# Head 0's split-precision products ordered by terms, and a new order of turns, normalising and evictions in the front of a transformer layer

**Trace summary.** One profiled execution on the slowest core, in us unless ns is written; L12 is line 12 of the kernel. 1 busy time (PEld: TensorE's weight loads), 2 busy tenths in 40 slices (PEclk: granted clock), 3 DMA queues, 4 the chain that ended last, 5 costly groups with the idle time before them and its releaser, 6 DMA issues.

```text
span 289.5 us, 5275 instructions; the slowest of 8 cores (288.8 to 289.5 us)
## 1 busy us (share of the span) xinstructions
PE 282.1 (97%) x1776; PEld 255.6 (88%) x1776; DVE 217.3 (75%) x445; ACT 185.9 (64%) x363; POOL 186.3 (64%) x155
## 2 busy tenths in 40 slices
PE   7999999999999999999999999999999999999995
PEld 7888888888988898999989898999898999899994
DVE  5868798786876868786878687777878686576873
ACT  2347597959595666766766757576665756584552
POOL 3603858583829698796969696979789726481200
PEclk9999999999999999999999999999999999999998
DMA  7841746858655345456545354665252514300002
GB/s 169 253 132 37 178 114 157 223 138 218 159 133 121 98 115 128 118 128 196 158 103 140 83 123 156 150 162 126 72 130 70 132 46 105 80 2 1 0 2 72
DMA packets 19658, 34.23 MB, mean 118 GB/s; under 512 B 4592, under 2 KB 6640, under 8 KB 19632
## 3 DMA queue, kind: packets, MB, share of 16 engines
q1 hardware_dynamic: 19248, 32.92, 44.4%
q0 software_dynamic: 384, 0.98, 1.4%
HBM read 13.70 MB, written 0.52 MB: 49 GB/s over the span
## 4 chain that ended last, share of the span: by engine, by line
PE 89%; DVE 4%; ACT 3%; issue 1%; POOL 1%; POOLq 0%; ACTq 0%; DVEq 0%
PE pj L794 42%; PE scores L794 18%; PE z_bank L908 16%; PE scores L940 4%; PE pj L950 2%; PE z_bank L800 2%; PE scores L876 1%; PE z_bank L893 1%; DVE scores L728 1%; DVE probs L737 1%; PE pj L861 1%; ACT probsT_hi L636 1%; PE scores L813 1%; ACT k_hi L603 1%; POOL probsT_lo L543 1%
## 5 line engine op out<-in xcount | busy, mean ns | idle before, releaser
L543 POOL TENSOR_TENSOR probsT_lo<-arena,probsT_hi 128x1024 fp32r<-128x1024 f32 (+3 forms) x60 | 92.4, 1577 | 54.4 <-ACT probsT_hi L636 54.4
L625 ACT ACTIVATE probs<-scores,neg_max 128x256 f32<-128x256 f32 (+3 forms) x60 | 47.7, 795 | 29.2 <-DVE neg_max L728 29.0
L728 DVE CUSTOM_DVE_ANT_0 scores<-scores,hidden_keys 128x256 f32<-128x256 f32 (+1 forms) x64 | 52.6, 825 | 14.6 <-PE scores L794 14.5
L737 DVE STREAM_TRANSPOSE probs<-probs 128x256 f32<-128x256 f32 (+3 forms) x60 | 50.5, 842 | 12.5 <-ACT probs L625 12.4
L636 ACT ACTIVATE probsT_hi<-arena 128x1024 fp32r<-128x1024 f32 (+3 forms) x60 | 42.4, 735 | 0.0
L611 ACT ACTIVATE v_hi<-pj 128x512 fp32r<-128x512 f32 x32 | 19.1, 598 | 30.5 <-PE pj L794 30.5
L794 PE MATMUL pj<-xT_hi,w_qk_hi 128*128 128x512 f32 x96 | 38.0, 396 | 0.1
L794 PE MATMUL pj<-xT_lo,w_qk_hi 128*128 128x512 f32 x96 | 37.7, 393 | 0.0
L794 PE MATMUL pj<-w_v_hi,xT_hi 128*128 128x256 f32 x128 | 36.6, 286 | 0.9 <-DVE xT_lo L678 0.3
L794 PE MATMUL pj<-xT_hi,w_qk_lo 128*128 128x512 f32 x96 | 37.4, 389 | 0.0
L794 PE MATMUL pj<-w_v_hi,xT_lo 128*128 128x256 f32 x128 | 36.1, 282 | 0.0
(11 more groups left out here) (112 smaller groups left out, 697.6 us busy)
## 6 DMA issues: line engine op xcount, KB each, us to landing
arena<-probs SPq DMA_DIRECT2D x228, 80.0 KB, 2.1
raw_qkv<-wqkv SPq DMA_DIRECT2D x24, 256.0 KB, 3.4
raw_ff<-w SPq DMA_DIRECT2D x3, 704.0 KB, 5.2
raw_o<-wo SPq DMA_DIRECT2D x8, 256.0 KB, 4.1
raw_ff<-w SPq DMA_DIRECT2D x2, 640.0 KB, 5.7
arena<-xk SPq DMA_DIRECT2D x4, 256.0 KB, 4.4
arena<-probs POOLq DMA_DIRECT2D x12, 80.0 KB, 2.9
stream<-xq SPq DMA_DIRECT2D x1, 512.0 KB, 6.3
```

The lines of the kernel that those rows point to most:

```text
L543: gp.tensor_tensor(turned_probs("lo", r), cells_of(turned[h % 2], r), turned_probs("hi", r).bitcast(f32), ALU.subtract).then_inc(pl_done, 1)
L625: sc.activation(cells_of(probs[h % 2][:, :], i), by_cell(src), ACT.Exp, bias=neg_max[:, h, i:i + 1], scale=-1.0, accum_out=row).then_inc(s ...
L728: ve.tensor_tensor_reduce(out=tile, in0=tile, in1=hidden_keys[:, S - keys_of(i):], scale=1.0, scalar=LARGEST, op0=ALU.add, op1=ALU.min, ac ...
L737: ve.transpose(own, own).then_inc(tr_done, 1)
```

**Old kernel.**

- time, median of 2 runs: 291.35 us (291.26 to 291.44)
- profiled execution, its own time: 291.3 us
- its span, slowest core: 289.5 us (all cores 288.8 to 289.5)
- TensorE busy: 282.1 us, 97%
- VectorE busy: 217.3 us, 75%
- ScalarE busy: 185.9 us, 64%
- GpSimd busy: 186.3 us, 64%
- share of the chain that ended last: PE 89%, DVE 4%, ACT 3%, issue 1%, POOL 1%
- granted TensorE clock, mean: 0.997 to 1.000

**Reference program.**

```python
def attn(x, W_K, W_Q, W_V, W_O):
    k = einsum('ihd,bpd->biph', W_K, x); q = einsum('ihd,bpd->biph', W_Q, x); v = einsum('ihd,bpd->biph', W_V, x)
    scores = einsum('biph,biqh->biqp', k, q)
    attn = softmax(causal_mask(scores) / sqrt(d_head))
    z = einsum('biqp,biph->biqh', attn, v)
    return einsum('df,bqf->bqd', W_O, z_flat)
x = x + attn(layernorm(x), W_K, W_Q, W_V, W_O)
y = layernorm(x)
x = x + (sigmoid(y @ quant(w1).T) * (y @ quant(w2).T)) @ quant(w3).T
```

**Patch.** In head 0, V and QK products are issued by a new function, `product_by_terms`: all hi-hi matmuls first, then the other two terms, each with its own wait, in an order given for each product. For V the two key blocks of a bank go through one term together. The six filler matmuls between the second turn and the first V are left out. On TensorE QK 0 of head 0 goes ahead of the third turn; on ScalarE the hi part of V 1 goes ahead of that of the third turn; on VectorE the normalising of the fourth block goes ahead of the lo part of V 0.

```diff
--- before.py
+++ after.py
@@ -46,10 +46,10 @@
 WARM_UP = 12
 
 PE_BEFORE = [
-    ("FILL", 0, 2), ("L", 0, 0), ("L", 1, 0), ("FILL", 1, 3), ("V", 0, 0), ("V", 0, 1), ("L", 2, 0), ("QK", 0, 0), ("L", 3, 0),
-    ("V", 0, 2), ("QK", 0, 1), ("QK", 0, 2), ("S", 0, 0), ("S", 0, 1), ("V", 0, 3), ("S", 0, 2), ("S", 0, 3), ("QK", 1, 0),
-    ("QK", 1, 1), ("V", 1, 0), ("V", 1, 1), ("S", 1, 0), ("QK", 1, 2), ("S", 1, 1), ("V", 1, 2), ("S", 1, 2), ("S", 1, 3),
-    ("QK", 2, 0), ("QK", 2, 1), ("V", 1, 3), ("QK", 2, 2),
+    ("FILL", 0, 2), ("L", 0, 0), ("L", 1, 0), ("V", 0, 0), ("V", 0, 1), ("QK", 0, 0), ("L", 2, 0), ("L", 3, 0), ("V", 0, 2),
+    ("QK", 0, 1), ("QK", 0, 2), ("S", 0, 0), ("S", 0, 1), ("V", 0, 3), ("S", 0, 2), ("S", 0, 3), ("QK", 1, 0), ("QK", 1, 1),
+    ("V", 1, 0), ("V", 1, 1), ("S", 1, 0), ("QK", 1, 2), ("S", 1, 1), ("V", 1, 2), ("S", 1, 2), ("S", 1, 3), ("QK", 2, 0),
+    ("QK", 2, 1), ("V", 1, 3), ("QK", 2, 2),
 ]
 PE_HEAD = [
     ("S", 0, 0), ("S", 0, 1), ("AV", -2, 0), ("AV", -2, 1), ("S", 0, 2), ("S", 0, 3), ("AV", -2, 2), ("AV", -2, 3), ("V", 0, 0),
@@ -65,7 +65,7 @@
     ("DN", 1, 1), ("DN", 1, 2), ("DN", 1, 3), ("DN", 1, 4), ("DN", 1, 5),
 ]
 ACT_BEFORE = [
-    ("W", 0, 0), ("L", 0, 0), ("W", 0, 1), ("L", 1, 0), ("V", 0, 0), ("L", 2, 0), ("V", 0, 1), ("L", 3, 0), ("QK", 0, 0),
+    ("W", 0, 0), ("L", 0, 0), ("W", 0, 1), ("L", 1, 0), ("V", 0, 0), ("V", 0, 1), ("L", 2, 0), ("L", 3, 0), ("QK", 0, 0),
     ("V", 0, 2), ("QK", 0, 1), ("QK", 0, 2), ("S", 0, 0), ("W", 0, 2), ("S", 0, 1), ("S", 0, 2), ("W", 0, 3), ("V", 0, 3),
     ("S", 0, 3), ("QK", 1, 0), ("QK", 1, 1), ("W", 0, 4), ("V", 1, 0), ("V", 1, 1), ("QK", 1, 2), ("W", 0, 5), ("S", 1, 0),
     ("S", 1, 1), ("W", 1, 4), ("V", 1, 2), ("S", 1, 2), ("PH", 0, 0), ("QK", 2, 0), ("S", 1, 3), ("PH", 0, 1), ("QK", 2, 1),
@@ -85,7 +85,7 @@
 ]
 DVE_BEFORE = [
     ("N", 0, 0), ("N", 1, 0), ("NA", 0, 0), ("NA", 1, 0), ("L", 0, 0), ("N", 2, 0), ("L", 1, 0), ("N", 3, 0), ("NA", 2, 0),
-    ("V", 0, 0), ("NA", 3, 0), ("L", 2, 0), ("V", 0, 1), ("L", 3, 0), ("QK", 0, 0), ("V", 0, 2), ("QK", 0, 1), ("S", 0, 0),
+    ("NA", 3, 0), ("V", 0, 0), ("L", 2, 0), ("V", 0, 1), ("L", 3, 0), ("QK", 0, 0), ("V", 0, 2), ("QK", 0, 1), ("S", 0, 0),
     ("QK", 0, 2), ("S", 0, 1), ("TR", 0, 0), ("S", 0, 2), ("TR", 0, 1), ("S", 0, 3), ("TR", 0, 2), ("V", 0, 3), ("TR", 0, 3),
     ("QK", 1, 0), ("QK", 1, 1), ("S", 1, 0), ("R", 0, 0), ("V", 1, 0), ("V", 1, 1), ("QK", 1, 2), ("S", 1, 1), ("TR", 1, 0),
     ("S", 1, 2), ("TR", 1, 1), ("S", 1, 3), ("V", 1, 2), ("TR", 1, 2), ("QK", 2, 0), ("TR", 1, 3), ("R", 1, 0), ("QK", 2, 1),
@@ -795,6 +795,17 @@
                 return last
 
 
+            def product_by_terms(dsts, pairs, terms):
+
+                for n, (a_part, b_part, waits) in enumerate(terms):
+                    for s, count in waits:
+                        pe.wait_ge(s, count)
+                    for d, (dst, todo) in enumerate(zip(dsts, pairs)):
+                        for t, (a, b) in enumerate(todo):
+                            last = te.matmul(dst, a(a_part), b(b_part), start=(n, d, t) == (0, 0, 0),
+                                             stop=n == len(terms) - 1 and t == DT - 1, skip_group_check=True)
+                return last
+
             pe.wait_ge(const_made, 4)
             for _ in range(WARM_UP):
                 last = te.matmul(z_bank[:, 0:P], ident[:, :], ident[:, :], start=True, stop=True)
@@ -816,26 +827,36 @@
                     for _ in range(i):
                         te.matmul(pj_ring[-1][:, 0:P], ident[:, :], ident[:, :], start=True, stop=True)
                 elif kind == "QK":
-                    if h == 0 and i < 2:
-                        pe.wait_ge(ln_lo, XN // 2 if i == 0 else XN)
-
+                    pairs = [(lambda n, t=t: w_qk[h % HG, n][:, 0 if i == 1 else 1, t, :], lambda n, t=t: qk_rows(n, t, i))
+                             for t in range(DT)]
                     pj_free(pe, kind, h, i)
+                    if h == 0:
+
+                        n = W_AT["qk_0", 0] + 1
+                        terms = {0: [("hi", "hi", [(w_hi, n), (ln_hi, XN // 2)]), ("hi", "lo", [(ln_lo, XN // 2)]),
+                                     ("lo", "hi", [(w_split, n)])],
+                                 1: [("hi", "hi", [(ln_hi, XN)]), ("lo", "hi", []), ("hi", "lo", [(ln_lo, XN)])],
+                                 2: [("hi", "hi", []), ("hi", "lo", []), ("lo", "hi", [])]}[i]
+                        product_by_terms([pj_bank(kind, h, i)[:, :]], [pairs], terms).then_inc(pj_done, 1)
+                        continue
                     if i == 0:
                         pe.wait_ge(w_split, W_AT[f"qk_{h % HG}", h // HG] + 1)
-                    product(pj_bank(kind, h, i)[:, :], [(lambda n, t=t: w_qk[h % HG, n][:, 0 if i == 1 else 1, t, :],
-                                                         lambda n, t=t: qk_rows(n, t, i)) for t in range(DT)]).then_inc(pj_done, 1)
+                    product(pj_bank(kind, h, i)[:, :], pairs).then_inc(pj_done, 1)
                 elif kind == "V":
+                    pj_free(pe, kind, h, i)
+                    dsts = [pj_bank(kind, h, i)[:, b * GW:(b + 1) * GW] for b in range(2)]
+                    pairs = [[(lambda n, t=t, kb=kb: xT[n][:, t, kb * P:(kb + 1) * P], lambda n, t=t: w_v[h % 2, n][:, t, :])
+                              for t in range(DT)] for kb in (2 * i, 2 * i + 1)]
                     if h == 0:
-                        pe.wait_ge(ln_lo, i + 1)
-
-                    pj_free(pe, kind, h, i)
+
+                        n = W_AT["v", 0] + 1
+                        terms = [("hi", "hi", [(w_hi, n), (ln_hi, i + 1)]), ("lo", "hi", [(ln_lo, i + 1)]), ("hi", "lo", [(w_split, n)])]
+                        product_by_terms(dsts, pairs, terms if i == 0 else [terms[0], terms[2], terms[1]]).then_inc(pj_done, 1)
+                        continue
                     if i == 0:
                         pe.wait_ge(w_split, W_AT["v", h] + 1)
                     for b in range(2):
-                        kb = 2 * i + b
-                        last = product(pj_bank(kind, h, i)[:, b * GW:(b + 1) * GW],
-                                       [(lambda n, t=t: xT[n][:, t, kb * P:(kb + 1) * P], lambda n, t=t: w_v[h % 2, n][:, t, :])
-                                        for t in range(DT)])
+                        last = product(dsts[b], pairs[b])
                     last.then_inc(pj_done, 1)
                 elif kind == "S":
 
```

**Predicted.** TensorE was taken to bound the kernel, busy 97% of the span. Filling its holes between 8 and 20 us was to bring the first scores 0.45 us sooner: 291.35 - 0.45 = 290.9 us, range 290.2 to 291.6.

**Effect.** Change in run time: -0.21%.

The changed kernel takes 290.87 us (median) beside 291.41 us of the kernel before in the same series. The ratio is 0.9979 with a 95% interval of 0.9972 to 0.9985, so it is faster by 0.61 us (0.4 to 0.8), far less than 2%. The comparison uses the fast executions alone, which are 18 of the 26 of the changed kernel (their median is 290.77 us), as the other eight took 306.8 to 307.3 us with a granted clock down to 0.90 on some cores; all 25 of the kernel before were fast.

What follows compares the result with a forecast made beforehand.

Steps and rivals of the forecast that it cites:

- First hole: TensorE's wait for xT_lo before V 0: start at about 9.15 instead of 9.89 us, product ending some 0.4 us sooner.
- Second hole: TensorE's wait before the last block's turn: normalising unmoved, turn at about 14.85 instead of 15.23 us, V 2 hardly moved.
- QK 1: Its wait for xT_lo on TensorE: start at about 16.95 instead of 17.24 us, QK 2 ending about 0.3 us sooner.
- To the end: Behind the first scores: no front wait for a transfer, so nearly all of 0.45 us reaches the end.
- The slower way: PSUM ring: VectorE's later evictions start V 2 and QK 1 0.3 us later, giving 291.65 us; no separate chance given.

**Why the prediction was right, and which of its terms were mis-sized.**

The prediction was a gain of 0.45 us at the first scores, carried whole to the end, 290.9 us. Measured were 0.61 us in the time (290.87 us) and 0.77 us at the first scores on an undisturbed core (one of those with the shortest distances, which agree within 0.05 us). "Distance" below is the time from a core's first statistics to its first scores matmul. That the time came out so near is partly luck: the front gave 0.32 us more than was forecast, and only 0.61 of its 0.77 us showed in the time.

**Main cause.** The first scores come 0.77 us sooner, 15.51 us instead of 16.28 after a core's first statistics, and the remaining 269 us stay as they were. The gain has two parts.

The larger, 0.53 us, is that V 2 starts sooner (11.01 us from the first statistics instead of 11.54), because QK 0 no longer stands on TensorE between the third and the fourth turn. The fourth turn then starts when its block is normalised (10.41 instead of 11.18). With the third turn put back ahead of QK 0 on TensorE, and nothing else, the distance was 16.06 us: 0.55 of the 0.77 were lost.

The smaller, about 0.24 us, is QK 1 itself. Before, it waited for the lo part of the fourth turn, and its first two matmuls then started 0.34 us apart where later ones start 0.23 us apart. Issued by terms it follows V 2 without a gap: from V 2's start to QK 1's start it takes 0.12 us less, and from there until ScalarE takes it 0.13 us less. Issuing head 0's products by terms with the old order of steps gave just this part: the distance was 16.05 us, 0.23 less than before (ratio 0.9985, 0.9976 to 0.9994). With only QK put back to its old waits in the changed kernel the distance was 15.95, 0.44 more than 15.51: V 2 is earlier there, so the same wait is longer.

The new order pays only with the terms. Alone it cost 0.73 us (17.01; ratio 1.0020, 1.0011 to 1.0029), for two reasons that its trace shows: V 0 waited 0.99 us for GpSimd's w_v_lo and QK 0 then held the third turn back until 10.51 us, and V 2 stood idle 0.98 us for the third turn's lo part. With the terms the third turn starts at 9.49, and V 2 doesn't wait for that lo part. No run separates the two. Nor did a run put back ScalarE's part of the new order alone (V 1's hi part ahead of the third turn's).

**First hole: right in kind, too small.** The prediction had V 0 waiting for VectorE's xT_lo and ending 0.4 us sooner. On the slowest core that was the last to come. On core 0, xT_lo was out at 5.59 us from the first statistics and V 0 started at 6.16, just after GpSimd's w_v_lo at 6.01; w_v_lo set it on most cores. V 0 ended 1.0 us sooner. Of that 0.54 came from the terms (with them and the six fillers ScalarE takes V 0 at 7.32 instead of 7.86), and 0.47 from leaving out the fillers (6.85). The amount counted for less than it measures: with the six fillers back in the changed kernel V 0 started 0.67 us later and the scores 0.28 us later.

**Second hole: the mis-sized term.** The prediction let the fourth turn start 0.4 us sooner, held back by a normalising that "the change doesn't move", and had V 2 hardly move, as its bank came free only then. The fourth turn started 0.77 us sooner and V 2 0.53. Both terms were read from the slowest core, where the fourth block was normalised 11.14 us from the first statistics; on the others it was 10.64 to 10.99. That core was slow for a reason that doesn't belong to the change: its warm-up matmuls ended at 7.19 us and its fillers at 8.04, so that its first turn started 4.19 us from the first statistics, with the block ready 0.8 us before. The normalising also moved, on typical cores from 10.65 to 10.35, since VectorE no longer takes V 0's lo part first. That exchange is worth little: with it undone the fourth turn came 0.3 us later, V 2 0.12 and the scores 0.1.

**QK 1: too small, and a step without a source.** QK 1 was to start 0.3 us sooner; it started 0.65 us sooner. Between those 0.3 us and the 0.45 us at the scores the prediction added 0.15 us that no row accounted for. The runs show what stands in that place: the 0.13 us that QK 1 saves after its start, because it no longer starts out of a wait.

**To the end: right.** The prediction found no transfer that the front waits for and carried the gain through. From first scores to the end the eight cores take 269.0 to 269.2 us before and 268.95 to 269.14 after. In the slower kernel with the order alone it is 268.94 to 269.30, so a loss travels as faithfully as a gain.

**The slower way came, but small.** The prediction's rival was that VectorE's late eviction of V 0 holds back V 2 and QK 1, which would then start 0.3 us later than before. V 2 is held: it starts 0.60 us behind the start of the fourth turn on all eight cores, just after its bank is free, and 0.42 behind it when V 0 is evicted first. That costs 0.18 us, and V 2 still starts 0.53 us sooner than before.

**Why 0.61 and not 0.77** is open. The time is that of the slowest of eight cores, and at times one of them gets a block of keys late: in the profiled execution after, core 3 had a distance of 16.66 us where the others had 15.51 to 15.92. But late inputs on the slowest core are not the whole of it, as the middle core gains no more. The middle of the eight spans averages 289.22 us over 51 executions of the kernel before (in the series of the experiments) and 288.66 over 19 of the changed one, 0.56 us less. One cause shows in the traces: the kernel before had slack that the changed one has used up. With the terms alone, three cores whose first turn came 0.1 to 0.3 us late still had 16.04 to 16.06 us. In the changed kernel such a core has its fourth block normalised at 10.77 instead of 10.35, and the fourth turn now waits for just that: the distance was 15.92 instead of 15.51, and with QK's old waits four cores with the normalising that late had 16.33 to 16.35 instead of 15.95. How much of the difference that makes is not measured.

The busy share said nothing here: TensorE is at 97% before and after. The Trainium skill (Perfetto Trace Analysis, "Identifying the Most-Contended Engine") says that TensorE's busy share is no good measure of distance to the roofline, because matmuls are pipelined. The trace agrees: before, a 512-column matmul of QK 1 lasts 0.39 us in its row, and the next one starts 0.23 us after it. The Trainium skill also advises (Perfetto Trace Analysis, "Optimization Strategy") to find the gaps and make what they wait for start sooner or complete faster. The runs agree in part. With V 0's gap shortened and the order left as it was, the third turn did not move, 0.61 us of idle time stood ahead of it, and 0.23 of the 0.77 us came of it.

**What to carry to other kernels.**

A wait on all operands of a split product is really several waits. Issue the terms in the order in which their operands come, but change the list behind it too: the time freed must be given to work that is ready, or it becomes the next wait. Size such a change on a typical core, counted from a common event, and not on the slowest core without asking what made it slow: here it was a late input in one profile and the kernel's own warm-up in the other. A front without slack also passes on every small delay that the old one absorbed. Distances between two events on each core show effects of 0.1 us where whole times leave overlapping intervals.

**What the runs showed of the hardware that I had not expected.**

The front repeats to 0.02 us on the undisturbed cores: the first scores are at 16.27 to 16.29 us on five of eight before, and V 0's start is at 6.15 to 6.17 us on seven.

The spread of the others has two sources. One is arrivals, as on the core that got a key block at 5.74 us. The other is TensorE: the same 24 warm-up rows start at 1.70 us on every core before and end anywhere from 6.05 to 7.19 us, while the profile gives a granted clock of 1.00 from 1.70 to 6.90 us on all eight. Where they end late and the inputs come early, the first turn is late.

The granted clock stayed 0.997 to 1.000 with the six fillers taken out, and V 1's matmuls, which come after them, start 0.12 us apart with and without them. So nothing had hung on them in that respect.
